# Reordering a two-layer kernel at two places: the last convolution units, a gating step, and the normalisation of the last pair

## The chip, the cores and the metric

The kernel runs on one core of a Trainium2 chip. The metric is device time in microseconds (us): the kernel before took 352.05 us, the median of three runs (349.12 to 352.96). The engines are TensorE (PE, matrix products and transposes), VectorE (DVE), ScalarE (ACT), GpSimd (POOL) and SyncE (SP), which here only issues transfers. Each engine works through its own list of instructions in the order in which they are written, and waits on semaphores for the others.

## The reference

Two layers act on x, of shape (8, 128, 256). Each is a sequence mixer and then a mixture of experts, each added to x with a gate:

```python
x = x + tanh(g_xattn[0]) * L0_xattn(ctx, ctx, layernorm(x), ssm_kernel, D, 8)  # long causal convolution
x = x + tanh(g_ffn[0])   * L0_ffn(layernorm(x), ...)   # 64 experts of width 32, top 6, plus a shared one
x = x + tanh(g_xattn[1]) * L1_wkv(time_decay, time_first, layernorm(x), ctx)   # a recurrence over 128 rows
x = x + tanh(g_ffn[1])   * L1_ffn(layernorm(x), ...)   # 8 experts of width 176, top 2, plus a shared one
```

The convolution of layer 0 takes the outer product of the context with itself, convolves it along the sequence, multiplies by the normalised x and sums over 8 elements. The routing of layer 0 is: `scores = sigmoid(x @ w_gate)`, the six best of 64 (the mask), weights divided by their sum, and an expert takes at most 128 tokens, so that each token's place among those of its expert must be counted. Each expert computes `silu(x @ gate) * (x @ value)` and then `@ w_down`. The recurrence of layer 1 comes out as a numerator divided by a denominator, both running sums along the sequence.

## The kernel before

**Pairs and groups.** The batch of 8 is worked in 4 pairs (TB = 2) of 256 tokens. There are eight steps: steps 0 to 3 are the experts of layer 0 for the four pairs, steps 4 to 7 those of layer 1. Step m has 9 groups of expert columns in layer 0 and 7 in layer 1, 64 in all; q counts them through (step 5 begins at q = 43, step 6 at q = 50). Every engine's list is written by hand as one loop over q, and within a group the order of the calls is the order of the work.

**Split precision.** Each float32 product is made of three: inputs and weights are split into a high part (rounded, on ScalarE) and a low part (what is left, on GpSimd). For group q, TensorE runs `up(q)` (gate and value products into PSUM tile U), ScalarE takes the silu, VectorE multiplies (`act_of`, tile av), GpSimd multiplies some groups by the routing weights (`weigh`, L558), ScalarE makes the high part (`high(q - 5)`, L782, tile hT_hi), GpSimd the low part (`low(q - 5)`, L567, tile hT_lo), and TensorE runs `down(q - 6)` (L1001) into PSUM tile DN.  `high(q)` waits until `down(q - 2)` has left its buffer.

**Routing.** For the next step TensorE turns the normalised x (`pre`), makes the logits (L921); ScalarE takes an exponential (tile es); VectorE makes the scores (`sigmoid`, tile sc), the best six (`best`, L1186 to L1190) and the mask (`chosen0`, L1199, tile maskb); TensorE counts places (L928 to L932); GpSimd multiplies mask, scores and inverse sum (`gating0`, L594 and L596, tile msc); VectorE joins both (`weights0`, L1215, tile g_tok); TensorE turns it (`gT`) and it goes to memory and comes back as rows on all partitions (tile G).

**The convolution's second half** is 16 units, numbers 16 to 31, of which 23 to 31 run among the first groups by the table CONV_AT. TensorE convolves (`conv(k)`, L874 for an even k, L876 and L877 for an odd one), VectorE multiplies (L1121) and sums the unit before (L1128); the last unit sums twice. At q = 6 TensorE turns the result of the last two pairs (`o_turn`, L837 into DN), once all 32 units are summed, and VectorE adds it to x (`add_conv`, L1163). `down(0)` waits for that addition. At q = 7 TensorE runs `up(7)`, `places(1)`, `down(0)` and `down(1)`.

**The recurrence** of a pair runs beside layer 1's steps: normalised x2 (`normed2`, ScalarE, tile xn2, which the profile names xn at L730) is turned (`kT`), two scans follow on VectorE, and the quotient y (`divided` on GpSimd, L580 and L582, in the same memory as xn2) is turned back (`yT`) and added (`add_y`, L1309). The table Y_BEHIND places the y of pair 2 at q = 43 and of pair 3 at q = 51. The inverse deviations and their products with the mean are made on GpSimd: `rstd` (L537, L539) for the experts' normalisation, `rstd2` (L543, L545) for the recurrence's. Also at q = 43, in step 5's first group, GpSimd makes the `rstd2` of the last pair, and at q = 44 TensorE turns its normalised rows.

Of the kernel before, what the change touches and what calls it, by code (L numbers as in the profile page):

```python
# [32 lines left out]
NPAIR = B // TB  # L33
# [9 lines left out]
STEPS = 2 * NPAIR  # L43
# [90 lines left out]

CONV_AT = {0: (23, 24), 1: (25,), 2: (26,), 3: (27, 28), 4: (29,), 5: (30, 31)}

TURNED_AT = 6

# [4 lines left out]
HIGH0_AT = {0: (5,), 1: (6,), 2: (7,)}  # L145


FIRST = {"stats": 2, "norm": 4, "logits": 5, "best": None, "chosen": None, "places": 7, "weights": 8, "gT": 8}
LATER = {"stats": 0, "norm": 2, "logits": 3, "best": 4, "chosen": 5, "places": 6, "weights": 7, "gT": 8}
LAYER1 = {"stats": 0, "norm": 2, "logits": 3, "best": 4, "chosen": 4, "places": 5, "weights": 9, "gT": 6}  # L150
LAYER1_LATE = {"norm": 3, "logits": 4, "best": 4, "chosen": 4, "places": 5, "weights": 9, "gT": 6}

WKV0 = {"kT": 0, "values": 1, "scan_b": 1, "scan_a": 2, "inv0": 3, "inv1": 6, "divided": 7, "y": 8, "stats2": 7}
WKV1 = {"kT": 0, "values": 1, "scan_b": 1, "scan_a": 2, "inv0": 3, "inv1": 6, "stats2": 6}
# [2 lines left out]
Y_BEHIND = {(NPAIR + 1, 0): 2, (NPAIR + 2, 1): 3}  # L157
# [11 lines left out]
def route_at(n):  # L169
    return RT0 * min(n, NPAIR) + RT1 * max(n - NPAIR, 0)  # L170
# [19 lines left out]
def build(nc, small_d, x, ctx_t, ctx_rev, conv_pad, w0, w1, taps_d, gate_d, out):  # L190
    es = ExitStack()
    with es:
# [302 lines left out]
        def _(pool):  # L495
# [45 lines left out]
            def rstd2(p):  # L541
                pool.wait_ge(var2_ok, 2 * (p + 1))
                pool.tensor_tensor(rs2[:], ve2[:], nhalf[:, 0:TB], ALU.pow).then_inc(rs2_ok, 1)  # L543
                pool.wait_ge(rs2_ok, p + 1)
                pool.tensor_tensor(nb2[:], negm2[:], rs2[:], ALU.mult).then_inc(rstd2_ok, 1)  # L545
# [31 lines left out]
            def divided(p):  # L577
                pool.wait_ge(kT_ps, p + 1)
                pool.sem_inc(passed_pool, 1)
                pool.tensor_copy(yt[:, :, :, 0:1], ct[:, p % 2, :, :, 0:1]).then_inc(y_ok, 1)  # L580
                pool.wait_ge(wk, WK * p + WK)
                pool.tensor_tensor(yt[:, :, :, 1:R], own_v[:, :, :, 1:R], ek[:, :, :, 2:R + 1], ALU.mult)\  # L582
                    .then_inc(y_ok, 1)
# [51 lines left out]
            for q in range(QN):  # L635
                m, g = place(q)
                if q >= LAG - 1:
                    low(q - (LAG - 1))
                p, at, rec = m - 2, routing(m), recurrence(m)
                if m > NPAIR and g == 0 and m - 3 < NPAIR:  # L640
                    divided(m - 3)
                if 0 < m <= NPAIR and g == at["stats"] or (m, g) in Y_BEHIND:
                    rstd(m + 1)
                if 0 <= p < 2 and g == rec["divided"]:
                    divided(p)
                if m > 1 and g == 0 and m - 2 == NPAIR - 1:
                    rstd2(m - 2)
                for k in WEIGHED_AT.get(q, ()):
                    weigh(k)
                if m >= NPAIR:  # L650
                    weigh(q)
                for k in LOW0_AT.get(q, ()):
                    low0(k)
                if q == 1:
                    gating0(0)
                if q in Z_AT:
                    z_of(Z_AT[q])
                if q == 2:
                    counted(0)
                    rstd(1)  # L660
                if m < STEPS - 1 and g == at["norm"]:
                    xT_low(m + 1)
                if 0 <= p < NPAIR and g == rec["values"]:
                    with_values(p)
                if m < STEPS - 1 and g == at["places"]:
                    (gating0 if m + 1 < NPAIR else gating1)(m + 1)
                if m + 1 < NPAIR - 1 and g == at["weights"]:
                    counted(m + 1)
                if 0 < m < NPAIR and g == NG0 - 1:
                    rstd2(m - 1)  # L670
                if (m, g) in SPLIT_AT:
                    low1(SPLIT_AT[m, g])
# [162 lines left out]
        def _(pe):  # L835
# [181 lines left out]
            def yT(p):  # L1017
                pe.wait_ge(y_ok, 2 * (p + 1))
                pe.wait_ge(xT_hi_ok, p + 4)
                for b in range(TB):  # L1020
                    for t in range(NT):
                        mm = turn(TURN[:, b * C + t * P:b * C + (t + 1) * P], yt[:, t, b, :])
                mm.then_inc(yT_ps, 1)
# [4 lines left out]
            for q in range(QN + LAG):  # L1028
                m, g = place(min(q, QN - 1))
                if q < QN:  # L1030
                    p, at, rec = m - 2, routing(m), recurrence(m)
                    up(q)
                    if q == 2:
                        places(0)
                    if q == 3:
                        gT(0)
                    if 0 <= p < NPAIR and g == rec["kT"]:
                        kT(p)
                    if m < STEPS - 1:
                        if g == at["norm"]:  # L1040
                            pre(m + 1)
                        if g == at["logits"]:
                            logits(m + 1)
                        if m + 1 < NPAIR and g == at["places"]:
                            places(m + 1)
                        if g == at["gT"]:
                            gT(m + 1)
                if (m, g) in Y_BEHIND:
                    yT(Y_BEHIND[m, g])
                for k in CONV_AT.get(q, ()):  # L1050
                    conv(k)
                if q == TURNED_AT:
                    o_turn(2)
                    o_turn(3)
                if q == TURNED_AT + 1:
                    down(TURNED_AT - LAG)
                if q >= LAG and q != TURNED_AT:
                    down(q - LAG)
                if q < QN and 0 <= p < 2 and g == QS[m + 1] - QS[m] - 1:
                    yT(p)  # L1060

# [2 lines left out]
        def _(dve):  # L1064
# [67 lines left out]
            def unit(k):  # L1132
                multiplied(k)
                if k % HALF:
                    summed(k - 1)
                if k % HALF == HALF - 1:
                    summed(k)
# [29 lines left out]
            def sigmoid(n):  # L1167
                at = route_at(n)
                dve.wait_ge(exp_ok, n + 1)
                if n > 0:  # L1170
                    dve.wait_ge(g_ok, n)
                after(dve.tensor_scalar(sc[:, :, 0:E0], es0[:], 1.0, None, ALU.add), route, at + 1)
                after(dve.reciprocal(sc[:, :, 0:E0], sc[:, :, 0:E0]), route, at + 2)
# [148 lines left out]
            for q in range(QN):  # L1322
                m, g = place(q)
# [28 lines left out]
                    add_y(Y_BEHIND[m, g])  # L1352
                    stats(n)
                for i, k in enumerate(CONV_AT.get(q, ())):
                    if q == 5 and i == 0:
                        sigmoid(1)
                        best(sc, TOP0, E0, route_at(1) + 2)
                        chosen0(1)
                    unit(k)
                    if q == 0 and i == 0:  # L1360
                        chosen0(0)
                if q == TURNED_AT:
# [105 lines left out]
```

## Time and profile before

| | before |
|---|---|
| median of three runs | 352.05 us |
| the profiled execution's own time | 350.21 us |
| its span on the core | 348.5 us |
| PE busy, 2596 matmuls | 326.9 us, 94% |
| DVE busy | 216.7 us, 62% |
| POOL busy | 207.6 us, 60% |
| ACT busy | 178.8 us, 51% |
| granted TensorE clock | full in every slice |

The span is the time from the first to the last instruction of one profiled execution, and that execution's own time lies 1.7 us above it. TensorE is busy for nearly the whole of the span; a row of the waits tells where it was not, and which engine and line it waited for. In the timelines a row is one instruction or some of one kind in a row, with the start and the duration; in brackets stands how long its engine had been idle before it, and what ended that.

### The profile page before, as it was taken

The numbers are of one execution on the slowest core, as the hardware profiler recorded it, in microseconds if no ns is written. First come the engines' busy times: TensorE is split into PE (matmuls) and PEld (weight loads), VectorE is DVE, ScalarE is ACT, GpSimd is POOL, SyncE is SP. The second block draws the span as 40 slices with busy tenths as digits, with TensorE's granted clock in tenths as the row PEclk, the third lists the DMA queues.
The fourth block names the chain that finished last, engine by engine and source line by source line (L and its number), as shares of the span: only waits on it lengthen the run. The fifth ranks groups of instructions, "written<-read, shape, count | busy, mean of one in ns | idle before, by whom it ended". The sixth has DMA issues, their size and how long they took to land.

```text
span 348.5 us, 6957 instructions
## 1 busy us (share of the span) xinstructions
PE 326.9 (94%) x2596; PEld 317.6 (91%) x2596; DVE 216.7 (62%) x435; ACT 178.8 (51%) x284; POOL 207.6 (60%) x221
## 2 busy tenths in 40 slices
PE   0999999997899999999999999999899899999996
PEld 0788889986799999999999999999899899999996
DVE  3699999565432656987688664778268833522353
ACT  1569377351356249643676449563585325532222
POOL 3988689160985366927486667997585345323210
PEclk9999999999999999999999999999999999999999
DMA  7998999844532204220256652222021123031200
GB/s 206 377 415 281 192 184 191 172 133 156 202 116 68 62 0 99 64 60 32 65 155 182 194 163 55 62 63 51 27 61 32 54 56 84 23 93 40 52 30 32
DMA packets 26865, 39.95 MB, mean 115 GB/s; under 512 B 4112, under 2 KB 22480, under 8 KB 26832
## 3 DMA queue, kind: packets, MB, share of 16 engines
q1 hardware_dynamic: 25648, 32.93, 31.5%
q0 software_dynamic: 1152, 6.55, 9.9%
q8 instruction: 21, 0.34, 0.4%
q14 instruction: 12, 0.10, 0.1%
q10 hardware_dynamic: 32, 0.02, 0.0%
HBM read 38.12 MB, written 1.37 MB: 113 GB/s over the span
## 4 chain that ended last, share of the span: by engine, by line
PE 70%; DVE 9%; issue 8%; DMA 4%; POOL 4%; ACT 3%; SPq 1%; DVEq 0%; ACTq 0%; POOLq 0%
PE U L968 37%; PE DN L1001 22%; PE U L874 3%; PE U L876 2%; PE M L837 2%; PE U L877 2%; DMA gate_rows<-gts 2%; POOL av L558 2%; DVE oc L1128 2%; DMA small<-in_small 1%; PE M L921 1%; DVE prod L1121 1%; DVE bst L1149 1%; DVE sa L1282 1%; DVE sil L1234 1%
## 5 line engine op out<-in xcount | busy, mean ns | idle before, releaser
L968 PE MATMUL U<-xT_hi,w_hi 128*128 128x256 f32 x488 | 127.1, 283 | 0.0
L968 PE MATMUL U<-xT_hi,w_lo 128*128 128x256 f32 x488 | 125.2, 280 | 0.0
L567 POOL TENSOR_TENSOR hT_lo<-av,hT_hi 128x512 fp32r<-128x512 f32 x55 | 75.6, 1374 | 62.1 <-ACT hT_hi L782 62.0
L968 PE MATMUL U<-xT_lo,w_hi 128*128 128x256 f32 x488 | 96.7, 280 | 0.0
L968 PEld LDWEIGHTS U<-xT_hi,w_hi 128*128 128x128 f32 x488 | 92.0, 189 | 0.6
L968 PEld LDWEIGHTS U<-xT_hi,w_lo 128*128 128x128 f32 x488 | 92.1, 189 | 0.2
L968 PEld LDWEIGHTS U<-xT_lo,w_hi 128*128 128x128 f32 x488 | 74.3, 188 | 0.0
L782 ACT ACTIVATE hT_hi<-av 128x512 fp32r<-128x512 f32 x60 | 37.9, 632 | 61.6 <-PE DN L1001 59.5
L1234 DVE TENSOR_TENSOR sil<-G,U 128x512 f32<-128x512 f32 x44 | 30.1, 683 | 58.2 <-PE U L968 58.1
L1001 PE MATMUL DN<-w_hi,hT_hi 128*128 128x256 f32 (+1 forms) x248 | 64.0, 291 | 1.2 <-DVE xs L1249 1.2
L1001 PE MATMUL DN<-w_lo,hT_hi 128*128 128x256 f32 (+1 forms) x248 | 61.5, 281 | 0.0
L1001 PEld LDWEIGHTS DN<-w_hi,hT_hi 128*128 128x128 f32 (+1 forms) x248 | 46.8, 189 | 2.3 <-issue 2.0
L1001 PEld LDWEIGHTS DN<-w_lo,hT_hi 128*128 128x128 f32 (+1 forms) x248 | 46.7, 188 | 0.0
L1001 PE MATMUL DN<-w_hi,hT_lo 128*128 128x256 f32 (+1 forms) x248 | 39.7, 280 | 0.0
L588 POOL TENSOR_TENSOR w_lo<-w_raw,w_hi 128x512 fp32r<-128x512 f32 x21 | 29.1, 1386 | 16.1 <-ACT w_hi L795 16.0
L388 POOL TENSOR_TENSOR z<-cr 128x512 f32<-128x512 f32 x31 | 33.0, 1134 | 7.9 <-DMA cr<-in_ctx_rev 5.4
L763 ACT ACTIVATE U<-U 128x512 f32<-128x512 f32 x44 | 25.6, 581 | 20.7 <-PE U L968 20.6
L1237 DVE TENSOR_TENSOR av<-sil,U 128x512 f32<-128x512 f32 x44 | 30.2, 687 | 7.6 <-ACT U L763 3.4
L1001 PEld LDWEIGHTS DN<-w_hi,hT_lo 128*128 128x128 f32 (+1 forms) x248 | 33.9, 189 | 0.0
L1245 DVE TENSOR_TENSOR av<-sil,U 128x512 f32<-128x512 f32 x16 | 10.9, 682 | 24.5 <-PE U L968 14.7
L1128 DVE TENSOR_REDUCE oc<-prod 128x64 f32<-128x512 f32 x32 | 21.4, 675 | 0.0
L874 PE MATMUL U<-z,tz 128*128 128x256 f32 x40 | 11.3, 408 | 9.5 <-DVE tz L1096 9.5
(145 smaller groups left out, 471.4 us busy)
## 6 DMA issues: line engine op xcount, KB each, us to landing
G<-gate_rows SPq DMA_DIRECT2D x136, 64.0 KB, 2.1
w_raw<-in_w SPq DMA_DIRECT2D x8, 800.0 KB, 14.0
w_lo<-in_w POOLq DMA_DIRECT2D x8, 800.0 KB, 9.1
w_raw<-in_w SPq DMA_DIRECT2D x10, 512.0 KB, 4.3
G<-gate_rows SPq DMA_DIRECT2D x16, 128.0 KB, 3.2
xs<-in_x SPq DMA_DIRECT2D x2, 512.0 KB, 5.4
tz<-taps_with_d SPq DMA_DIRECT2D x1, 1024.0 KB, 9.1
ct<-in_ctx_t SPq DMA_DIRECT2D x4, 256.0 KB, 5.5
```

Of the source, the lines that this page charges most:

```text
L388: engine.tensor_tensor(z[:, t, v % ZR].rearrange("p (g j i) -> p g j i", j=HD, i=HD), rows.unsqueeze(3).to_broadcast(whole), rows.unsqueez ...
L567: pool.tensor_tensor(hT_lo[:, q % 2], av[:, q % AVR], hT_hi[:, q % 2].bitcast(F32), ALU.subtract).then_inc(hT_lo_ok, 1)
L588: pool.tensor_tensor(lo, raw, hi.bitcast(F32), ALU.subtract).then_inc(s1_lo, 1)
L763: act.activation(gate, gate, ACT.Silu).then_inc(sil_ok, 1)
L782: act.activation(hT_hi[:, q % 2].rearrange("p j k -> p (j k)"), av[:, q % AVR].rearrange("p j k -> p (j k)"), ACT.Copy).then_inc(hT_hi_ok, 1)
L874: mm = pe.matmul(bank, tap[:, 0:P], of(z[:, 0, v % ZR]), start=True, stop=True)
L968: mm = pe.matmul(dst, w[:, col + t * step:col + t * step + P], xp[:, n % 2, t, :], start=(i == 0), stop=(i == len(parts) - 1))
L1001: mm = pe.matmul(DN[:, i, 0:C], h[0:rows, q % 2, j, i * P:(i + 1) * P], w[0:rows, at:at + C], start=(g == 0 and k == 0 and (j, w) == parts ...
L1128: dve.tensor_reduce(oc[s][:, t, :, hp * 2 * HD:(hp + 1) * 2 * HD], prod[:, k % PR].rearrange("p (b r i) -> p b r i", b=HB, i=HD), AX.X, AL ...
L1234: dve.tensor_tensor(t, G[:, i % GR].rearrange("p j k -> p (j k)"), value, ALU.mult).then_inc(t_ok, 1)
L1237: dve.tensor_tensor(to, t, gate, ALU.mult).then_inc(av_ok, 1)
L1245: dve.tensor_tensor(to, t, value, ALU.mult).then_inc(av_ok, 1)
```

## The change

Five things are written in another order; nothing is added or taken away, and every engine has as many instructions as before.

```diff
-CONV_AT = {0: (23, 24), 1: (25,), 2: (26,), 3: (27, 28), 4: (29,), 5: (30, 31)}
+CONV_AT = {0: (23, 24), 1: (25,), 2: (26,), 3: (27, 28), 4: (29, 30), 5: (31,)}

+FIRST = {... "gating": 6}     # "places" is 7
+LATER = {... "gating": 6}     # "places" is 6
+LAYER1 = {... "gating": 5}    # "places" is 5
+LAYER1_LATE = {... "gating": 5}
@@ GpSimd
+                if m > 1 and g == 0 and m - 2 == NPAIR - 1:
+                    rstd2(m - 2)
                 if 0 < m <= NPAIR and g == at["stats"] or (m, g) in Y_BEHIND:
                     rstd(m + 1)
                 if 0 <= p < 2 and g == rec["divided"]:
                     divided(p)
-                if m > 1 and g == 0 and m - 2 == NPAIR - 1:
-                    rstd2(m - 2)
@@ GpSimd
-                if m < STEPS - 1 and g == at["places"]:
+                if m < STEPS - 1 and g == at["gating"]:
                     (gating0 if m + 1 < NPAIR else gating1)(m + 1)
@@ TensorE
-                if (m, g) in Y_BEHIND:
-                    yT(Y_BEHIND[m, g])
                 for k in CONV_AT.get(q, ()):
                     conv(k)
...
                 if q >= LAG and q != TURNED_AT:
                     down(q - LAG)
+                if (m, g) in Y_BEHIND:
+                    yT(Y_BEHIND[m, g])
@@ VectorE
                 for i, k in enumerate(CONV_AT.get(q, ())):
-                    if q == 5 and i == 0:
+                    if q == 5:
                         sigmoid(1)
+                    unit(k)
+                    if q == 5:
                         best(sc, TOP0, E0, route_at(1) + 2)
                         chosen0(1)
-                    unit(k)
```

Only step 0 has another number for the gating than for the places, so only `gating0(1)` moves, from q = 7 to q = 6.

VectorE at q = 4 and 5 (L1121 and L1128 are a convolution unit's product and sum, L1245 the product of group 5's experts, L1172 and L1173 the scores of pair 1, and L1186 the first of the instructions that end in its mask):

```order
+L1121 TENSOR_TENSOR prod<-DN,qt 128x512
+L1128 TENSOR_REDUCE oc<-prod 128x4x16
 L1245 TENSOR_TENSOR av<-sil,U 128x512
 L1172 TENSOR_SCALAR sc<-es 128x2x64
 L1173 RECIPROCAL sc<-sc 128x2x64
+L1121 TENSOR_TENSOR prod<-DN,qt 128x512
+L1128 TENSOR_REDUCE oc<-prod 128x4x16 x2
 L1186 MAX v<-sc 128x8 x2
...
-L1121 TENSOR_TENSOR prod<-DN,qt 128x512
-L1128 TENSOR_REDUCE oc<-prod 128x4x16
-L1121 TENSOR_TENSOR prod<-DN,qt 128x512
-L1128 TENSOR_REDUCE oc<-prod 128x4x16 x2
```

Unit 30 now stands ahead of group 5's product, and unit 31 between the scores and the choice of the best, instead of both behind the mask. On TensorE `conv(30)` stands ahead of `up(5)` instead of behind it and the logits of pair 1.

GpSimd at q = 6 and 7 (L567 is the low part, L558 the weighing, L594 and L596 the gate products of pair 1):

```order
 L558 TENSOR_TENSOR av<-av,G 128x512 x2
+L594 TENSOR_TENSOR msc<-maskb,sc 128x128
+L596 TENSOR_TENSOR msc<-msc,rden 128x128
 L567 TENSOR_TENSOR hT_lo<-av,hT_hi 128x512
 L558 TENSOR_TENSOR av<-av,G 128x512 x2
-L594 TENSOR_TENSOR msc<-maskb,sc 128x128
-L596 TENSOR_TENSOR msc<-msc,rden 128x128
```

The two gate products stand one low part and two weighings earlier.

At q = 43, first TensorE (L1001 is `down(37)`, L837 here `yT(2)`), then GpSimd (L582 is the quotient y of pair 2, L543 and L545 `rstd2(3)`, L537 and L539 `rstd(6)`):

```order
+L1001 MATMUL DN<-w_lo,hT_hi 128x256
+L1001 MATMUL DN<-w_hi,hT_lo 128x256 x4
 L837 MATMUL M<-ident,xn 128x128 x4
-L1001 MATMUL DN<-w_hi,hT_hi 128x256
-L1001 MATMUL DN<-w_lo,hT_hi 128x256
```

```order
 L582 TENSOR_TENSOR xn<-own_v,ek 128x4x127
+L543 TENSOR_TENSOR rs<-ve,nhalf 128x2
+L545 TENSOR_TENSOR nb<-negm,rs 128x2
 L537 TENSOR_TENSOR rs<-ve,nhalf 128x2
 L539 TENSOR_TENSOR nb<-negm,rs 128x2
-L543 TENSOR_TENSOR rs<-ve,nhalf 128x2
-L545 TENSOR_TENSOR nb<-negm,rs 128x2
```

The four transposes of y now follow the twelve matmuls of `down(37)`, and at q = 51 in the same way those of `down(45)`; on GpSimd the last pair's `rstd2` goes ahead of `rstd(6)`.

## Rows read from the trace of the kernel before

**Rows 1.** The head of the profile page.
```profile
span 348.5 us, 6957 instructions
```
**Rows 2.** Waits of TensorE: waiting line, what it waited for, total us, times, longest.
```profile
PE DN L837 <- DVE oc L1128: 3.0, 1, 3.0
PE M L837 <- ACT xn L730: 1.8, 2, 1.3
PE M L837 <- DVE g_tok L1215: 1.5, 1, 1.5
PE DN L1001 <- DVE xs L1249: 1.2, 1, 1.2
```
**Rows 3.** Timeline of TensorE, 72 to 92 us: start, duration, what, idle before.
```profile
74.57 0.59 PE L877 MATMUL DN<-z,tz 128*128 128x256 f32 x2
80.95 1.09 PE L837 MATMUL DN<-ident,oc 128*128 128x128 f32 x8 [2.96 <-DVE oc L1128]
84.71 0.20 PE L928 MATMUL M<-maskb,tri 128*128 128x64 bf16 x1
84.96 0.38 PE L1001 MATMUL DN<-w_hi,hT_hi 64*128 64x256 f32 x1
91.82 0.41 PE L837 MATMUL M<-ident,g_tok 128*64 128x128 f32 x2 [1.55 <-DVE g_tok L1215]
```
**Rows 4.** Timeline of VectorE, 72 to 83 us.
```profile
72.86 0.54 DVE L1172 TENSOR_SCALAR sc<-es 128x128 f32<-128x128 f32 x1 [0.46 <-ACT es L740]
74.65 0.35 DVE L1186 MAX8 v<-sc 128x8 f32<-128x64 f32 x2
76.61 1.30 DVE L1199 TENSOR_SCALAR maskb<-left 128x128 bf16<-128x128 f32 x1
79.03 0.67 DVE L1121 TENSOR_TENSOR prod<-DN,qt 128x512 f32<-128x512 f32 x1
79.63 1.26 DVE L1128 TENSOR_REDUCE oc<-prod 128x64 f32<-128x512 f32 x2
81.64 1.41 DVE L1163 SCALAR_TENSOR_TENSOR xs<-DN,gt,xs 128x512 f32<-128x512 f32 x2 [0.15 <-PE DN L837]
```
**Rows 5.** Line 1199's instructions over the whole span: duration ns min, median, max.
```profile
L1199 DVE TENSOR_SCALAR maskb<-left x4: 227/228/1301, 52.8 to 156.7; 128x128 bf16<-128x128 f32 x4
```
**Rows 6.** Timelines of ScalarE (first row) and GpSimd, 72 to 96 us.
```profile
72.55 0.28 ACT L740 ACTIVATE es<-M 128x128 f32<-128x128 f32 x1 [0.30 <-PE M L921]
...
75.29 2.54 POOL L558 TENSOR_TENSOR av<-av,G 128x512 f32<-128x512 f32 x2
86.74 1.29 POOL L567 TENSOR_TENSOR hT_lo<-av,hT_hi 128x512 fp32r<-128x512 f32 x1 [8.90 <-ACT hT_hi L782]
...
90.48 0.42 POOL L594 TENSOR_TENSOR msc<-maskb,sc 128x128 f32<-128x128 bf16 x1
...
95.82 1.29 POOL L567 TENSOR_TENSOR hT_lo<-av,hT_hi 128x512 fp32r<-128x512 f32 x1
```
**Rows 7.** The chain that ended last, at 98 us: start, duration, what.
```profile
98.85 1.42 PE DN L1001 x12
```
**Rows 8.** Timeline of TensorE, 243 to 274 us.
```profile
243.05 0.66 PE L837 MATMUL M<-ident,xn 128*128 128x128 f32 x4 [0.56 <-POOL xn L582]
249.31 0.66 PE L837 MATMUL M<-ident,xn 128*128 128x128 f32 x4 [1.30 <-ACT xn L730]
...
273.83 0.36 PE L1001 MATMUL DN<-w_hi,hT_hi 128*128 128x256 f32 x1 [1.23 <-DVE xs L1249]
```
**Rows 9.** Timelines of VectorE and ScalarE, 242 to 274 us.
```profile
242.94 0.15 DVE L1279 TENSOR_SCALAR negm<-mv 128x2 f32<-128x2 f32 x1
...
248.17 1.09 ACT L730 ACTIVATE xn<-xs,nb,rs 128x256 f32<-128x256 f32 x2 [6.48 <-POOL nb L545]
250.80 1.28 ACT L752 ACT_TABLE_LOAD   x1
...
272.94 0.74 DVE L1249 SCALAR_TENSOR_TENSOR xs<-DN,gt,xs 128x512 f32<-128x512 f32 x1
```

More of the change, by code:

```diff
@@ L145 @@
 HIGH0_AT = {0: (5,), 1: (6,), 2: (7,)}
[L148 to L151, printed above, removed]
+FIRST = {"stats": 2, "norm": 4, "logits": 5, "best": None, "chosen": None, "places": 7, "weights": 8, "gT": 8, "gating": 6}
+LATER = {"stats": 0, "norm": 2, "logits": 3, "best": 4, "chosen": 5, "places": 6, "weights": 7, "gT": 8, "gating": 6}
+LAYER1 = {"stats": 0, "norm": 2, "logits": 3, "best": 4, "chosen": 4, "places": 5, "weights": 9, "gT": 6, "gating": 5}
+LAYER1_LATE = {"norm": 3, "logits": 4, "best": 4, "chosen": 4, "places": 5, "weights": 9, "gT": 6, "gating": 5}
 WKV0 = {"kT": 0, "values": 1, "scan_b": 1, "scan_a": 2, "inv0": 3, "inv1": 6, "divided": 7, "y": 8, "stats2": 7}
```

## The prediction

> **What bounds the kernel now.** I read the head of the page first: the span is 348.5 us [rows 1], of a profiled execution of 350.21 us. TensorE is busy for 94% of it, so the second view is the list of its waits, since only they can be taken away by another order. It names four waits that lie behind the place where the change begins [rows 2], and the timeline of TensorE adds a fifth, of 0.56 us for y's quotient [rows 8]. They are the ceiling of any gain: 3.0 + 1.8 + 1.5 + 1.2 + 0.56 = 8.1 us. Of the 1.8, only 1.30 lies where the change acts [rows 8]; the rest, 0.5, stays. The timelines of the other engines then show what each wait hangs on.
>
> **Step 1: the last two convolution units.** TensorE's transposes into DN wait 2.96 us, until 80.95, for the last of 32 sums [rows 3]. TensorE itself was free at 80.95 - 2.96 = 77.99. The convolution of unit 31 had ended at 74.57 + 0.59 = 75.16 [rows 3], yet its product began only at 79.03 [rows 4]: VectorE first finished the mask (76.61 + 1.30 = 77.91) and did unit 30. In the new order TensorE does the same matmuls up to 75.16, but group 5's products and the logits stand behind conv(30). No row here has a price for its four matmuls; two of another unit take 0.59 [rows 3], so between 0.6 and 1.2, and I take 1.0. The exponential thus starts at 72.55 + 1.0 = 73.55 and ends at 73.83 [rows 6]. From the first score instruction to the first MAX it took 74.65 - 72.86 = 1.79 [rows 4], so unit 31's product starts at 75.65, behind 75.16. Product and two sums took 79.63 + 1.26 - 79.03 = 1.86 [rows 4] and end at 77.51, which is 0.48 ahead of 77.99. Unit 30 falls into idle time before. The wait goes: **-2.96 us**, with nothing left over if conv(30) takes 1.2.
>
> **Step 2: what is put behind it.** The best six and the mask now come behind unit 31. From MAX to the mask's start it took 76.61 - 74.65 = 1.96 [rows 4], so the mask starts at 79.5. It took 1.30 here while two weighings ran on GpSimd (75.29 to 77.83) and ended at 77.91, just behind them [rows 4, 6]; the same instruction takes 0.23 otherwise [rows 5]. The weighings move by about 0.5, since ScalarE makes their predecessor's high part behind the later exponential, and end at 78.3; I take 0.23, and the mask is there at 79.7. Then come group 6's product, 0.6 (from 80.89 to 81.49, where VectorE was ready for the additions), and two additions, 1.41 [rows 4]: done at 81.7. down(0), which waits for them, is asked for at 84.96 - 2.96 = 82.0, and the places at 84.71 - 2.96 = 81.75 want the mask of 79.7 [rows 3]. Cost 0, with 0.3 to spare; if the mask takes 1.30, 0.8 is lost.
>
> The Trainium skill, "SBUF — State Buffer", section "Who interferes with whom", says that a VectorE tensor_scalar in a two-port mode and a GpSimd instruction exclude each other on a shared port pair, and whoever comes second waits in full. By that rule the trace agrees (1.30 against 0.23), and it speaks against this change wherever a score instruction would now start just behind a GpSimd one; that is rival C.
>
> **Step 3: the gate products.** g_tok's turn waits 1.55, until 91.82 [rows 3]. The products of mask and scores began only at 90.48, behind a low part that had waited 8.90 for its high part, and that for down(0), and behind two weighings [rows 6]. Now they need the mask alone: 79.7 plus two of 0.42 [rows 6], done at 80.6. VectorE then joins them behind the places (about 82.0) and group 7's product, by 83.5. The turn is asked for at 91.82 - 1.55 - 2.96 = 87.3. **-1.55 us**; 3.8 to spare. The price is that GpSimd stands before the mask from 78.3 to 79.7; its next work, the low part at 86.74 - 2.96 = 83.8, is not ready before.
>
> What is late next is GpSimd's row of low parts and weighings. It ran without a gap from 86.74 to 95.82 + 1.29 [rows 6]; moved by -2.96, and by -0.86 for the products that leave it, low(4) ends at 93.3. down(4) began at 98.85 [rows 7]; moved by the whole 4.51 it begins at 94.34, and wants the low part behind 8 of its 12 matmuls, at 95.3. So 2.0 us are to spare, and TensorE's lead of 4.51 us holds. SyncE's rows of G and its weight loads follow weighings and additions that all come sooner; I cost them at nothing, their cover being those 2.0.
>
> **Step 4: q = 43.** yT(2) waited 0.56 for the quotient, until 243.05 [rows 8]. Now the 1.42 us of down(37) (as down(4) [rows 7]) fill this: **-0.56**. yT(2) then begins at 243.05 - 0.56 + 1.42 = 243.9 and ends at 244.6, its addition 0.75 later, at 245.4.
>
> kT(3) waited 1.30, until 249.31 [rows 8], for ScalarE's rows, and these 6.48 for the last product of rstd2 [rows 9], which stood behind rstd(6) and so behind the addition of y and its statistics. Its own input was there at 242.94 + 0.15 = 243.1 [rows 9]. Placed first, two small products of together about 1.0 end at 244.1. ScalarE writes over y's memory and waits for yT(2) until 244.6, then takes 1.09 [rows 9]: 245.7. kT(3) is asked for at 249.31 - 1.30 - 0.56 = 247.45, and the addition it also waits for is done at 245.4. **-1.30**.
>
> **Step 5: the addition at q = 49.** down(43) waits 1.23, until 273.83, for an addition at 272.94 [rows 8, 9]. TensorE will ask 1.86 sooner, at 270.74, so VectorE has to be 3.09 sooner to clear it. Its shift is that of the exponentials of k: ScalarE's table load at 250.80 stood 1.54 behind the rows that ended at 249.26 [rows 9]. Now 245.7 + 1.54 = 247.3, 3.5 sooner; kT(3) ends at 248.1, before the table is there. Bounds for VectorE: 1.86 if it only follows TensorE (the 1.23 stays), 3.5 if nothing else holds it. I take 3.5, as ScalarE's idle time is what it stood behind: the addition ends at 273.68 - 3.5 = 270.2. **-1.23**.
>
> At q = 51 yT(3) comes 1.42 later. TensorE waited for nothing there [rows 2], and nothing but the addition of y and the next statistics hangs on it: between 0 and 1.4, taken as 0.
>
> **Sum.** 2.96 + 1.55 + 0.56 + 1.30 + 1.23 = 7.6 us: 350.21 - 7.6 = 342.6. The profiled execution lies 1.84 below the median of the runs, which would give 344.4. I forecast **343.5 us**, between the two.
>
> **Rivals.** About 1%, 3.5 us, is what a measurement of this kernel can tell from no change.
>
> B, chance 0.15: the second place gives little. TensorE arrives sooner at down(43), but VectorE, whose scans and products meet GpSimd's there, does not. For it: VectorE has over 16 us of work between the exponentials and that addition. Against it: all of it hangs on ScalarE's late rows. With a shift of 0 to 1.86 the gain is 4.5 to 6.4: 343.8 to 345.7, on the median's scale up to 347.5.
>
> C, chance 0.13: the first place gives little. A score instruction meets a GpSimd one (up to 1.28 more), unit 31 ends at 78.8, the additions at 83.0: 1.0 lost. Or VectorE finishes unit 31 no sooner than before and the reorder does not do what it says: 2.96 lost. That is 343.6 to 345.6, or up to 347.4 by the median.
>
> D, slower, chance 0.04: the mask holds GpSimd. The gate products stand ahead of low(2) and four weighings; if the mask is later than 83.8, all of them are late by as much. It decides from 83.8 + 2.0 = 85.8, 6 us later than worked out, and from there costs TensorE us for us. To eat the gain of 7.6 and 3.5 more, the mask must come at 96.9: 353.7 us. Nothing in VectorE's rows is so long.
>
> The forecast has 0.65; the 0.03 left are partial losses at both places, within 1%. **Range:** from 341.0, the ceiling of 8.1 off the profiled time and another 1.1 for the lowest run (349.12), to 347.6, where only one place gives its gain, counted from the median. **Chances:** faster by over 1%: the forecast and nearly all of B and C, less for what I don't see, 0.85; within 1%: 0.10; slower by over 1%: 0.05.
>
> **What would show it.** Right: TensorE's list has no wait for oc, g_tok, the quotient or the addition, and one of 0.5 for xn. Unit 31's product stands at 75.2 to 75.7, the mask near 79.7, the gate products behind it, low(2) near 83.8, the last pair's normalised rows near 244.6 minus 4.5 (all times of steps 4 and 5 appear 4.5 sooner). Wrong: down(0) waiting for the additions (step 2), a wait for hT_lo near 94 (step 3), or one for the addition at 266 to 270 (step 5).

## The result

The changed kernel takes 342.06 us, the median of six runs (340.79 to 342.94), against 351.43 us before (six runs, 349.12 to 352.96): a ratio of 0.9743, 95% interval 0.9713 to 0.9772. The forecast was 343.5 us in a range of 341.0 to 347.6, faster by over 1% with a chance of 0.85. The time lies within the range and 1.4 us under the forecast.

The head of the changed kernel's profile page:

```profile
span 340.3 us, 6957 instructions
...
PE 325.3 (96%) x2596; PEld 317.0 (93%) x2596; DVE 216.4 (64%) x435; ACT 179.2 (53%) x284; POOL 207.5 (61%) x221
```

The span is 8.2 us shorter than in [rows 1], with the same number of instructions and nearly the same busy times, so what went is idle time. TensorE's waits in the changed kernel, in the columns of [rows 2]:

```profile
PE U L874 <- DVE tz L1096: 9.4, 1, 9.4
PE DN L1001 <- POOL hT_lo L567: 1.0, 1, 1.0
PE DN L874 <- DVE prod L1121: 0.9, 1, 0.9
PE M L837 <- ACT xn L730: 0.5, 1, 0.5
PE DN L1001 <- DVE xs L1249: 0.3, 1, 0.3
```

The waits of 3.0, 1.5, 1.30 and 0.56 us have gone, that of 1.2 us for the addition is down to 0.3, and one of 1.0 us for a low part is new. The rows of TensorE that answer to [rows 3, 8]:

```profile
77.05 1.03 PE L837 MATMUL DN<-ident,oc 128*128 128x128 f32 x8
80.66 0.20 PE L928 MATMUL M<-maskb,tri 128*128 128x64 bf16 x1
86.07 0.38 PE L837 MATMUL M<-ident,g_tok 128*64 128x128 f32 x2
...
94.74 0.74 PE L1001 MATMUL DN<-w_hi,hT_lo 128*128 128x256 f32 x4 [0.97 <-POOL hT_lo L567]
...
242.20 0.60 PE L837 MATMUL M<-ident,xn 128*128 128x128 f32 x4
265.71 0.36 PE L1001 MATMUL DN<-w_hi,hT_hi 128*128 128x256 f32 x1 [0.28 <-DVE xs L1249]
```

Their starts, set against those before, say where the 8.2 us came from:

| place | before | changed | sooner by | of it new |
|---|---|---|---|---|
| conv(31), before any stall that the change touches | 73.27 | 72.43 | 0.84 | 0.84 |
| transposes of the last sums | 80.95 | 77.05 | 3.90 | 3.06 |
| turn of g_tok | 91.82 | 86.07 | 5.75 | 1.85 |
| transposes of step 2's rows (q = 11), behind down(4) | 102.94 | 98.06 | 4.88 | -0.87 |
| kT(3) | 249.31 | 242.20 | 7.11 | 2.23 |
| down(43) | 273.83 | 265.71 | 8.12 | 1.01 |

The first row is not the change's: the transposes at 21 us, whose order nothing touches, already lie 0.78 us apart (20.98 and 20.20), and the other kernels below have them between 19.88 and 21.16. Most of it lies between TensorE's first matmul and the transposes of the first sums, which begin at 14.49 us before and at 13.71 in the changed kernel. Rows of TensorE before (three) and changed (two):

```profile
9.54 2.05 PE L874 MATMUL U<-z,tz 128*128 128x256 f32 x4 [9.54 <-DVE tz L1096]
13.08 1.06 PE L876 MATMUL U<-z,tz 128*128 128x256 f32 x2
16.23 0.59 PE L876 MATMUL U<-z,tz 128*128 128x256 f32 x2
...
9.36 2.05 PE L874 MATMUL U<-z,tz 128*128 128x256 f32 x4 [9.36 <-DVE tz L1096]
12.84 0.60 PE L876 MATMUL U<-z,tz 128*128 128x256 f32 x2
```

Behind its first 9 us without work TensorE needs 1.06 us for two matmuls that take 0.59 later, and it stays so for a time that differs from one execution to the next. The stretch to the transposes takes 4.95 us before and 4.35 in the changed kernel, and 4.29 to 5.25 us over the profiles of all kernels here. The column of the granted clock shows 1.00 there, so that this is not in the mean clock of a run.

So in the trace the change is worth 7.3 us, against the 7.6 of the sum. The medians lie 9.4 us apart. The other 2.1 us are in no step of the prediction, and the experiments account for most of them.

### The profile page after: what moved, and what is told of

Its sections match the earlier page's. It is cut to its first block, busy times and chain, and to the rows that moved or that the text cites. A ratio compares the mean times of both kernels' runs of the same rounds, so it can differ in the third digit from the quotient of the medians.

```text
span 340.3 us, 6957 instructions
## 1 busy us (share of the span) xinstructions
PE 325.3 (96%) x2596; PEld 317.0 (93%) x2596; DVE 216.4 (64%) x435; ACT 179.2 (53%) x284; POOL 207.5 (61%) x221
## 4 chain that ended last, share of the span: by engine, by line
PE 75%; DVE 10%; issue 7%; ACT 3%; POOL 2%; DMA 1%; SPq 1%; DVEq 0%; ACTq 0%; POOLq 0%
PE U L968 39%; PE DN L1001 22%; PE U L874 3%; PE M L837 2%; PE U L876 2%; PE U L877 2%; DVE oc L1128 2%; DMA small<-in_small 1%; PE M L921 1%; DVE prod L1121 1%; POOL av L558 1%; POOL hT_lo L567 1%; DVE sb_ L1282 1%; DVE sa L1282 1%; DVE sil L1234 1%
## 5 line engine op out<-in xcount | busy, mean ns | idle before, releaser
L567 POOL TENSOR_TENSOR hT_lo<-av,hT_hi 128x512 fp32r<-128x512 f32 x55 | 75.6, 1375 | 55.9 <-ACT hT_hi L782 55.8
L1001 PE MATMUL DN<-w_hi,hT_hi 128*128 128x256 f32 (+1 forms) x248 | 63.9, 290 | 0.3 <-DVE xs L1249 0.3
L1001 PE MATMUL DN<-w_lo,hT_hi 128*128 128x256 f32 (+1 forms) x248 | 61.5, 281 | 0.0
L1001 PEld LDWEIGHTS DN<-w_hi,hT_hi 128*128 128x128 f32 (+1 forms) x248 | 46.8, 189 | 1.1 <-issue 0.8
L1001 PEld LDWEIGHTS DN<-w_lo,hT_hi 128*128 128x128 f32 (+1 forms) x248 | 46.7, 188 | 0.0
L1001 PE MATMUL DN<-w_hi,hT_lo 128*128 128x256 f32 (+1 forms) x248 | 39.8, 281 | 1.0 <-POOL hT_lo L567 1.0
L1001 PEld LDWEIGHTS DN<-w_hi,hT_lo 128*128 128x128 f32 (+1 forms) x248 | 33.8, 189 | 1.2 <-POOL hT_lo L567 1.2
L1245 DVE TENSOR_TENSOR av<-sil,U 128x512 f32<-128x512 f32 x16 | 11.0, 684 | 23.4 <-PE U L968 18.3
L1128 DVE TENSOR_REDUCE oc<-prod 128x64 f32<-128x512 f32 x32 | 21.5, 676 | 0.0
```

The source lines that it names most:

```text
L567: pool.tensor_tensor(hT_lo[:, q % 2], av[:, q % AVR], hT_hi[:, q % 2].bitcast(F32), ALU.subtract).then_inc(hT_lo_ok, 1)
L1001: mm = pe.matmul(DN[:, i, 0:C], h[0:rows, q % 2, j, i * P:(i + 1) * P], w[0:rows, at:at + C], start=(g == 0 and k == 0 and (j, w) == parts ...
L1128: dve.tensor_reduce(oc[s][:, t, :, hp * 2 * HD:(hp + 1) * 2 * HD], prod[:, k % PR].rearrange("p (b r i) -> p b r i", b=HB, i=HD), AX.X, AL ...
L1245: dve.tensor_tensor(to, t, value, ALU.mult).then_inc(av_ok, 1)
```

## The experiments

All were timed beside the kernel before, in three sets; its medians there were 351.19 (15 runs), 350.82 (23) and 351.47 (17). A difference between kernels of different sets is less certain than their ratios to the kernel before, which are given with it.

**One place at a time.** The first kernel has only the edits at q = 4 to 7 (CONV_AT, VectorE's order, the gate products), the second only those at q = 43 and 51.

> Only the change at q = 4 to 7: unit 30 sooner, unit 31 ahead of the choice of the best, the gate products ahead of the low part. Theory: the change is the sum of two independent places. In the changed kernel's trace this place took away waits of 2.96 and 1.55 us and about 0.2 us at each restart, and brought one of 0.97 us for a low part; so 3.7 to 4.2 us off, a ratio near 0.989. TensorE's list keeps the three waits near 240 to 275 us (0.56, 1.30, 1.23). Rival: the sooner arrival of TensorE moves the second place's waits as well, and the gain is that of the whole change less its removed waits, over 5 us (ratio under 0.986).

> Only the change at q = 43 and q = 51: the last pair's rstd2 first on GpSimd, the transposes of y behind the down products. Theory: waits of 0.56 and 1.30 go, and that of 1.23 for the addition shrinks to about 0.3; 2.8 to 3.4 us off, a ratio near 0.991; the waits of 2.96 and 1.55 us at 81 and 92 us stand as before. Rival: VectorE does not follow, the wait for the addition stays or grows, and 1.9 us or less come off (ratio 0.995 or more).

The first took 344.98 us, ratio 0.9828 (0.9785 to 0.9871); the second 348.48 us, ratio 0.9915 (0.9883 to 0.9947). In the first one's trace the three late waits stand at 0.57, 1.33 and 1.22 us, so the places are independent, and 0.9828 times 0.9915 is 0.9745, the whole change. But the first place gave 6.2 us, more than the 3.7 to 4.2 expected. The number is the one of the rival, but its mechanism is not there: the second place's waits have not moved, and the trace shows the waits that the theory names and no others gone. The second place gave 2.7 us, a little under the 2.8 to 3.4 expected. Its trace tells why the first gave more. It keeps the old order at the first place; one row of TensorE, and TensorE's stretches of 1 us (PE, PEld, DVE, ACT, POOL busy with instructions in brackets, then the granted clock, the DMA share and GB/s):

```profile
81.25 1.12 PE L837 MATMUL DN<-ident,oc 128*128 128x128 f32 x8 [3.47 <-DVE oc L1128]
```

```profile
80.00:81.00 1.00, 0.00 (x0) 0.00 (x0) 1.00 (x3) 0.00 (x0) 0.00 (x0) 1.00 0.45 145
81.00:82.00 1.00, 0.75 (x7) 0.75 (x8) 0.85 (x3) 0.00 (x0) 0.00 (x0) 1.00 0.34 98
82.00:83.00 1.00, 1.00 (x8) 1.00 (x6) 1.00 (x2) 0.00 (x0) 0.00 (x0) 0.59 0.00 0
83.00:84.00 1.00, 1.00 (x7) 1.00 (x6) 0.36 (x1) 0.00 (x0) 0.00 (x0) 0.50 0.00 0
84.00:85.00 1.00, 1.00 (x7) 1.00 (x7) 0.00 (x0) 0.02 (x1) 0.00 (x0) 0.50 0.66 78
85.00:86.00 1.00, 1.00 (x8) 1.00 (x8) 0.00 (x0) 0.58 (x1) 0.00 (x0) 0.71 0.74 266
86.00:87.00 1.00, 1.00 (x13) 0.91 (x12) 0.21 (x1) 0.00 (x0) 0.00 (x0) 1.00 0.98 389
```

After a pause of 3.47 us the granted clock stood at 0.50, the lower of TensorE's two levels (1.2 GHz), for over three microseconds of `up(7)`: 7 or 8 matmuls in a microsecond instead of 11. From the first transpose to the places it took 86.54 - 81.25 = 5.29 us, where it takes 3.76 at the full clock [rows 3]: 1.53 us lost. The profiled execution of the kernel before had a pause of 2.96 us and kept its clock. The mean clock that comes with every run tells how often it didn't: of the 15 runs of before, 9 had 0.995, that is some 3.5 us of 348 at half clock, and 6 had 1.000; the changed kernel's six runs all had 1.000. Over the 55 runs of before in the three sets, the 37 at 0.995 have a median of 351.47 us and the 18 at 1.000 one of 350.27. Of the second place's ten runs nine had 0.995; whether its edits make the fall more likely is not shown.

**Is it the pause?** Two kernels change its length alone. In the first, TensorE does 20 more matmuls in it, whose result is not used; in the second, VectorE does two statistics instructions more ahead of unit 30, whose result is not used either.

```diff
@@ TensorE of the kernel before
                 if q == TURNED_AT:
+                    pe.wait_ge(av_ok, TURNED_AT)
+                    for i in range(20):
+                        pe.matmul(U[1][:, 0, 0:TOK], w0_hi[:, SH0:SH0 + P], xT_hi[:, 0, 0, :], start=True, stop=True)
                     o_turn(2)
```

```diff
@@ VectorE of the kernel before
                         chosen0(1)
+                        for i in range(TB):
+                            dve.bn_stats(bst[:, i, :], xs[:, i, :])
                     unit(k)
```

> The kernel before with 20 more matmuls of 256 columns on TensorE ahead of the transposes at q = 6, into a part of U that up(7) writes anyway; their result is not used. They fill some 2.3 us of the pause of 2.96 to 3.5 us. Theory: in 9 of 15 runs of the kernel before, the mean granted clock was 0.995, since the pause at 78 to 81 us lets TensorE's clock fall to its half after it, which costs 1.5 us; filled, no run falls, all show 1.000, and the median comes to 349.0 to 350.2, though the kernel does more. Rival: the spread of the kernel before comes from the start of the program and the transfers; then the median stays at 351.2 and the spread at 348 to 353.

> The kernel before with two statistics instructions more on VectorE (0.75 us, result not used) between the mask and unit 30. Theory: the pause of TensorE before the transposes becomes 3.7 to 4.2 us in every run, the clock falls to its half behind it every time (mean 0.995 in all runs), and the time is 0.7 us more than that of the runs of before that fell: median 352 to 353.5, none below 351. Rival: the pause has nothing to do with the clock; all runs move by 0.75 and keep their spread, with some at 1.000 and near 349.5.

| kernel | median us | range | runs at 0.995 | ratio, 95% interval |
|---|---|---|---|---|
| before, timed beside them | 350.82 | 348.17 to 352.33 | 14 of 23 | |
| pause filled | 349.74 | 348.21 to 350.77 | 0 of 12 | 0.9968 (0.9946 to 0.9990) |
| pause longer | 352.15 | 349.00 to 353.19 | 11 of 12 | 1.0038 (1.0017 to 1.0060) |

A kernel that does 20 matmuls more is faster by 1.1 us, and in none of its runs does the clock fall behind the pause. The size fits: 1.5 us in 14 of 23 runs is 0.9 us in the mean (an estimate). The idle time left in front of the transposes is 1.5 us:

```profile
80.77 1.09 PE L837 MATMUL DN<-ident,oc 128*128 128x128 f32 x8 [1.54 <-DVE oc L1131]
```

The longer pause came out as expected but for one run, the one that was profiled: 349.0 us, at the full clock. Its pause was not longer:

```profile
79.56 1.09 PE L837 MATMUL DN<-ident,oc 128*128 128x128 f32 x8 [2.37 <-DVE oc L1128]
```

There both VectorE instructions that can meet GpSimd's had slipped past: the first score instruction took 0.23 us and the mask 0.27, where the kernel before shows 0.54 and 1.30 [rows 4], and the second place's kernel 1.06 and 1.28. The profiles with the old order on VectorE, side by side (us):

| profile | first score instruction | mask | pause | clock behind it |
|---|---|---|---|---|
| before | 0.54 | 1.30 | 2.96 | held |
| `rstd2` first, alone (below) | 0.84 | 1.28 | 3.25 | held |
| transposes of y behind `down(37)`, alone (below) | 0.97 | 1.30 | 3.39 | held |
| second place | 1.06 | 1.28 | 3.47 | fell |
| pause filled | 1.27 | 1.31 | filled | held |
| pause longer | 0.23 | 0.27 | 2.37, with 0.67 of added statistics | held |

In the first four the pause is 2.4 us and the time of the score instruction. That time is set by a weighing on GpSimd, which starts when its rows of G have landed: in each profile but the last the score instruction starts behind it and ends 0.07 to 0.08 us after it (73.40 against 72.05 + 1.27 in the kernel before). The mask starts 3.2 us after that end, and of GpSimd's next two weighings the later one just ahead of it (76.54 against 76.61 in the kernel before); in each of the five the mask ends 0.08 us behind that weighing. So the second meeting is no chance of its own: where the first happened, so did the second, and where the first did not, neither did. The old order has a pause that varies with this one meeting, and behind it a clock that falls in more than half of the runs (14 of 17 in the third set).

The Trainium skill, "TensorE: Matmul & The Clock Gate", section "What's actually happening", says that the lower level is the default and that the engine's recent activity sets the level. The traces agree in that the clock fell only behind a pause, and in the half pace behind the first 9 us without work. The length of the pause alone does not settle it here: the clock held after 2.96, 3.25 and 3.39 us and fell after 3.47, and after 2.74 at another place (at q = 43, below).

**The order on VectorE.** The changed kernel with the mask ahead of unit 31 again; unit 30 stays sooner.

```diff
@@ VectorE of the changed kernel
                     if q == 5:
                         sigmoid(1)
-                    unit(k)
-                    if q == 5:
                         best(sc, TOP0, E0, route_at(1) + 2)
                         chosen0(1)
+                    unit(k)
```

> The changed kernel with one part undone: on VectorE the best and the mask of pair 1 stand ahead of unit 31 again (unit 30 stays sooner). Theory: the mask's instruction now starts near 76.4 us, while GpSimd weighs until 77.5, and takes about 1.2 us again instead of 0.23 (shared port); unit 31 then ends near 79.4, and TensorE waits about 2.3 us for the sums at 77.1 instead of 0; 2.0 to 2.6 us over the changed kernel, near 344.4. Rival: there is no sharing, the mask takes 0.23 us, unit 31 ends near 78.4 and the wait is 1.3 us: 343.3.

It took 342.89 us, 0.8 over the changed kernel, ratio 0.9781 (0.9739 to 0.9822, which overlaps the changed kernel's 0.9713 to 0.9772); its six runs lie between 342.63 and 344.64. In the profiled one the mask (second row) was as short as the rival has it, and the wait 1.2 us:

```profile
73.25 0.23 DVE L1172 TENSOR_SCALAR sc<-es 128x128 f32<-128x128 f32 x1 [0.46 <-ACT es L740]
...
76.62 0.23 DVE L1199 TENSOR_SCALAR maskb<-left 128x128 bf16<-128x128 f32 x1
...
76.62 1.36 POOL L558 TENSOR_TENSOR av<-av,G 128x512 f32<-128x512 f32 x1
...
78.69 1.09 PE L837 MATMUL DN<-ident,oc 128*128 128x128 f32 x8 [1.17 <-DVE oc L1128]
```

This does not speak against a shared port: the mask and the second weighing start together at 76.62, so it got through between two weighings, and that weighing took 1.36 us instead of 1.28. In the kernel before the second weighing began at 76.54, the mask at 76.61, and it ended behind the weighing [rows 4, 6]. Under 0.1 us of difference between the engines decides about 1.07 us.

From the kernel before to this one the pause shrinks from 2.96 to 1.17 us, but these 1.79 us are not all the worth of unit 30's place: 1.07 are the mask's 0.23 in place of 1.30, and 0.31 the score instruction's 0.23 in place of 0.54. About 0.4 is left. That is what unit 30's place gives, since its product and sum leave the stretch ahead of unit 31 (1.19 us, from the row below to 79.03 [rows 4]), while the four matmuls of conv(30) put 0.9 us ahead of the scores (0.3 by these figures):

```profile
77.84 0.68 DVE L1121 TENSOR_TENSOR prod<-DN,qt 128x512 f32<-128x512 f32 x1
```

The order of unit 31 and the mask gives the last 1.17 us here, and where the mask meets a weighing, it keeps that from the transposes. Two runs of this experiment, 344.01 and 344.64, lie near the 344.4 that the theory has for such a meeting, but they were not profiled, so this is not shown. The wait of 1.17 costs less than itself in the end: the list of this kernel has no wait for a low part at down(4), and behind it TensorE is 0.3 us later than in the changed kernel, counted from equal starts.

The changed order still has the score instruction ahead of unit 31. In a second profile of the changed kernel it met a weighing and took 0.99 us instead of 0.23, and the transposes came only 0.1 us late, as there was time to spare:

```profile
72.88 0.99 DVE L1172 TENSOR_SCALAR sc<-es 128x128 f32<-128x128 f32 x1 [0.46 <-ACT es L740]
75.80 1.27 DVE L1128 TENSOR_REDUCE oc<-prod 128x64 f32<-128x512 f32 x2
...
77.12 1.09 PE L837 MATMUL DN<-ident,oc 128*128 128x128 f32 x8
```

**The gate products.** The changed kernel with `gating0(1)` at q = 7 again (`"gating": 7` in FIRST).

> The changed kernel with the gate products of pair 1 behind the low part and the two weighings again (at q = 7). Theory: TensorE waits 1.4 to 1.6 us for g_tok again, plus 0.2 to 0.3 at the restart, but comes later by as much to down(4), whose low part depends on GpSimd and on rows of G, so its wait of 0.97 us there goes: 0.7 to 1.0 us over the changed kernel, near 342.9. Rival: the two waits are independent, the 0.97 stays, and the time is 1.7 us over, 343.8.

It took 343.13 us, 1.1 over the changed kernel, ratio 0.9779 (0.9756 to 0.9801). TensorE's waits:

```profile
PE M L837 <- DVE g_tok L1215: 1.5, 1, 1.5
PE DN L874 <- DVE prod L1121: 0.9, 1, 0.9
PE M L837 <- ACT xn L730: 0.5, 1, 0.5
PE DN L1001 <- DVE xs L1249: 0.3, 1, 0.3
```

The 1.5 us are back and the wait for hT_lo is gone: the two stand in for each other, as the theory said. Moving the products took away 1.55 us, and the next limit gave back about 1; behind down(4) the trace is 0.8 us later than the changed kernel's, counted from equal starts. The times do not settle it against the rival's 1.7: the two kernels were timed in different sets, and by their ratios they lie 1.3 us apart, with intervals that touch. The trace does, since the 0.97 is gone.

**The new wait.** In the changed kernel GpSimd's weighing for group 7 waited for its rows of G (first a row of GpSimd, then the landing times of the G rows issued from 84 to 91 us):

```profile
91.53 1.29 POOL L558 TENSOR_TENSOR av<-av,G 128x512 f32<-128x512 f32 x1 [2.51 <-DMA G<-gate_rows]
```

```profile
L449 SPq DMA_DIRECT2D G<-gate_rows x8: 325/427/433, 85.3 to 88.5; - x8
...
DMA to landing us min/median/max: 2.2/2.5/4.9
```

In the experiment two of the three early weight loads of layer 1 and the loads of the values (1.5 MB) are issued at q = 13.

```diff
@@ SyncE of the changed kernel
-                    if n == 0 and g == TURNED_AT:
+                    if (n, g) in ((0, TURNED_AT), (1, 4)):
                         sp.wait_ge(x1_ok, NPAIR)
-                        for i in range(EARLY1):
+                        for i in ((0,), (1, 2))[n]:
...
-                        values(0)
-                        values(1)
+                        for p in range(2 * n):
+                            values(p)
```

> The changed kernel, with two of layer 1's three early weight loads and both loads of values issued behind the G rows of q = 13 (issued near 100 us instead of 80.5 to 82.5). Theory: TensorE's new wait of 0.97 us for a low part at 94.7 us comes from G rows that took 4.9 us to land instead of 2.0, behind those 1.5 MB of loads; with the loads away the rows land in 2 to 2.5 us, GpSimd's wait of 2.5 us for them goes, and so does TensorE's: 0.9 to 1.2 us under the changed kernel, 341.0. Rival: the rows are late because they are issued late (their buffer is freed by a weighing at 85.2), the landing stays near 4 to 5 us or GpSimd waits on, and the time stays at 342.0.

> The kernel with the later loads once more, beside the changed kernel. Theory: the rows of G landed late behind the loads in every run, so it lies 0.4 to 1.1 us under the changed kernel of the same call. Rival: its first result, 0.35 us under, was the chip's spread, and the two medians lie within 0.3 us.

> The changed kernel once more, beside the three others of this call: 341.5 to 342.3, all runs with the clock at 1.000, and TensorE's wait for a low part near 94 us in the profile again (0.5 to 1.0 us).

The G rows of the same stretch, issued at the same time:

```profile
L449 SPq DMA_DIRECT2D G<-gate_rows x9: 303/427/428, 85.3 to 90.9; - x9
...
DMA to landing us min/median/max: 1.8/2.0/2.1
```

Issued from the same 85.3 us on, they land 2.0 us after their issue (median) and never later than 2.1, GpSimd weighs without a gap, and no wait for hT_lo is left in either of the two traces. The transposes behind down(4) start at 96.93 (96.98 in the first) instead of 98.06, at nearly the same start of the program (20.14, 20.18 and 20.20 us): 1.1 us. The rival, late issue, is out, since the issue is where it was. In time the kernel took 341.71 us, 0.35 under the changed kernel's 342.06, where 0.9 to 1.2 had been expected, and then 341.13, beside 341.95 for the changed kernel (341.17 to 343.49, ratio 0.9733). The profile of the changed kernel shows the wait again, at 1.5 us, more than the 0.5 to 1.0 expected, and one of its six runs had a mean clock of 0.999. Timed together, the two lie 0.8 us apart; the intervals (0.9685 to 0.9727, and 0.9708 to 0.9758) still touch, so the trace shows the mechanism and its 1.1 us, and the times do no more than agree.

**The addition.** On top of the later loads, VectorE adds step 4's result ahead of group 48's product (`g == LAG - (m == NPAIR + 1)` in the condition of `add`).

> The changed kernel with the later loads, and on VectorE the addition of step 4's last result (L1249) ahead of group 48's product instead of behind it. Theory: the wait of 0.3 us for that addition at q = 49 goes, since it comes 1.4 us sooner; 0.3 us under the kernel with the later loads alone, near 341.2. Rival: group 48's product, 0.75 us later, delays what hangs on it, and nothing is gained.

It took 341.40 us (four runs, 341.20 to 341.52). The last wait for the addition is gone from its trace; against the 341.13 beside it the 0.3 us can't be seen. With 0.9706 and 0.9713 these two are the best versions, and no difference between them is measured.

**The parts at q = 43.**

> The kernel before with the last pair's rstd2 ahead of rstd(6) on GpSimd, and nothing else. Theory: the wait of 1.30 for xn goes and that of 1.23 for the addition falls to 0.3 or less, as ScalarE, no longer held for 6.5 us, makes the exponentials 3.5 us sooner; the wait of 0.56 for the quotient stays: 2.2 to 2.6 us off, near 348.8 (ratio 0.993), so this is nearly all of what the second place gives. Rival: the transposes of y behind down(37) are needed as well; without them 1.3 us or less come off.

> The kernel before with the transposes of y behind the down products at q = 43 and 51, and nothing else. Theory: the wait of 0.56 goes, but the addition of y comes 0.87 us later, and rstd2 still stands behind rstd(6), which hangs on it: kT(3) waits 2.7 us instead of 1.30, and the addition at q = 49 is as much late: 0.9 us slower than before (351.7, ratio 1.002 to 1.004). Rival: the parts are independent and this one gives its 0.56 us: 350.3.

`rstd2` first, alone, took 348.04 us, ratio 0.992 (0.9891 to 0.9949), 2.8 us off. In its trace the wait for the quotient stays and the 1.30 has gone:

```profile
PE DN L837 <- DVE oc L1128: 3.2, 1, 3.2
...
PE M L837 <- POOL xn L582: 0.6, 1, 0.6
PE M L837 <- ACT xn L730: 0.5, 1, 0.5
```

The wait of 1.23 for the addition is not in the list at all. So in the traces the transposes of y add 0.3 us to `rstd2`: their 0.56 goes, and 0.28 of the wait for the addition comes back. In time, 2.8 us against the second place's 2.7, nothing of it can be seen. The transposes behind `down(37)`, alone, give nothing: 351.62 us, ratio 1.0009 (0.9991 to 1.0028). The 0.9 us that the theory asked for cannot be told from zero, but the trace has its mechanism, and behind it the clock again (a row of TensorE, then its stretches):

```profile
250.41 0.90 PE L837 MATMUL M<-ident,xn 128*128 128x128 f32 x3 [2.74 <-ACT xn L730]
```

```profile
249.00:250.00 1.00, 0.00 (x0) 0.00 (x0) 0.00 (x0) 0.73 (x2) 0.19 (x1) 1.00 0.00 0
250.00:251.00 1.00, 0.59 (x3) 0.59 (x4) 0.00 (x0) 1.00 (x3) 0.04 (x1) 0.63 0.00 0
251.00:252.00 1.00, 1.00 (x7) 1.00 (x6) 0.00 (x0) 0.98 (x3) 1.00 (x1) 0.50 0.00 0
252.00:253.00 1.00, 1.00 (x6) 1.00 (x6) 0.69 (x1) 1.00 (x1) 1.00 (x2) 0.50 0.06 16
```

The wait grew from 1.30 to 2.74 us, and eight of its twelve runs show a mean clock of 0.99 and the other four 0.995, where the kernel before has 0.995 or 1.000. The wait for the addition is gone here too: with TensorE this late and slow, VectorE is in time.

## Why the prediction was right, and where not

- **Step 1 held.** Predicted -2.96 us, measured 3.06. Unit 31's product began at 74.48 instead of 75.65: 0.84 of this is the sooner start, 0.31 the first score instruction, which took 0.23 us and not the 0.54 of [rows 4], and the four matmuls of conv(30) cost 0.92 (the exponential at 72.63, against 72.55 - 0.84), within the bounds of 0.6 to 1.2. The 0.23 was luck, but nothing hung on it, as the second profile shows with 0.99.
- **Step 2 held.** The mask started at 77.94 and took 0.23 us; nothing waited for the additions. Rival C's meeting, of a score instruction and a weighing, cost nothing here: the one started at 72.94, the other ended at 72.96. In the second profile it happened, and cost 0.1 us, against the 1.0 that the rival has for 1.28 more: it took 0.76 more, and unit 31's sums still ended at 77.07.
- **Step 3 is half wrong.** The turn's wait went: 1.85 us with what a restart costs, 1.55 predicted. But "SyncE's rows of G and its weight loads ... I cost them at nothing, their cover being those 2.0" failed. The additions came sooner, so the weight loads left at 80.1 instead of 83.1 us, and the rows of G at 85.3 instead of 89.3. The distance shrank from 6.2 to 5.2 us, the first rows queued behind what was still on its way of the 2 MB of loads, and took up to 4.9 us. GpSimd waited 2.51 us for them; that used up the cover, which was 1.5 in the end, and cost 0.97 more. It is the sign that the prediction had named, a wait for hT_lo near 94. The experiment without the loads shows the cause, the one without the move that the wait goes with it.
- **Step 4 held.** Predicted -1.86 us, measured 2.23. Of its two parts `rstd2` carries nearly all; yT's move adds 0.3 us in the traces together with it, and alone it gives nothing.
- **Step 5 was sized a little too large.** VectorE's addition ended 8.1 us sooner, 3.2 of it since the row behind down(4), where I took 3.5 and TensorE needed more than its 3.09, as it was itself 2.23 sooner and not 1.86: 0.28 us are left, 1.01 measured against 1.23.
- **What the prediction left out is the clock.** It took the profiled execution, whose clock held behind the pause, for the kernel. Its sum of 7.6 fits the 7.3 us of the traces, in part by luck: the 0.87 that step 3 missed and the 0.22 of step 5 were mostly made up by waits that gave back more than they had lasted (0.10, 0.30 and 0.37 us). From the profiled execution the sum gave 342.6, and from the median of three runs 344.4, where 342.06 was measured. Three things meet in these 2.4 us. The median of three was high by 0.6 (351.43 over six runs, and 351.06 over the 55 of the experiments). Behind the pause of step 1 the clock fell in over half of the runs, at 1.5 us each; filling the pause bought 1.1 us. And the pause of the profiled execution was short: 3.25, 3.39 and 3.47 us in the three other profiles where it stands unaltered, 0.3 to 0.5 us more. How much of the gap belongs to each is not separated further. The sooner start, 0.84 us, is a difference of two profiled executions, and no run shows that it belongs to the medians.

Rivals B and D did not happen. The forecast of 343.5, between the two sums, came within 1.4 us, but what lay between the two sums was the clock and the length of the pause, which no term of it held.

## To carry to other kernels

A pause of TensorE should be priced with the clock behind it, and the mean clock of every run, not only that of the profiled one, says whether it is paid: a pause behind which the clock falls in some runs and holds in others makes the kernel's times spread. Before a wait's change is put down to a new order, the durations of the instructions ahead of it should be compared too, since here 1.38 of 1.79 us were meetings with GpSimd that the second kernel's profile does not have. When an order is tightened, list the transfers that it brings nearer to each other, since a load that starts sooner can delay small rows that others wait for. And take apart a change of several edits: here one of two at the same place carried nearly all, and the other alone gave nothing measurable.

## What the runs showed that was not expected

- Twenty more matmuls made the kernel 1.1 us faster (349.74 against 350.82), and no run of it shows the clock's fall.
- Behind its first 9 us without work TensorE runs at about half pace (1.06 us for two matmuls that take 0.59 later), while the profile's granted clock shows 1.00. The stretch to its first transposes took 4.29 to 5.25 us, from one execution to the next.
- A VectorE tensor_scalar of 128x128 takes 0.23 us, or up to 1.30 when it starts 0.07 us behind a GpSimd instruction; when both started in the same 0.01 us, the GpSimd instruction took 1.36 instead of 1.28. The Trainium skill, "SBUF — State Buffer", section "Who interferes with whom", has an exclusive port pair that whoever issues first holds for the whole instruction. The traces agree: six score instructions that began during a weighing and took 0.54 to 1.27 us ended 0.07 to 0.08 us behind it.
- One meeting brings on the next: in all five profiles with the old order in which the score instruction waited for a weighing, the mask behind it met a later one and took 1.28 to 1.31 us.
- A wait that goes gives back more than itself: 1.85 us for one of 1.55, 2.23 for 1.86. A wait is counted from the end of the last matmul before it, while without a wait the next matmul starts before that end (86.07 against 85.84 + 0.39). More came behind it: from the transposes of g_tok to down(2) it took 0.43 us after a wait (91.82 to 92.25 before) and 0.13 without one (86.07 to 86.20).
